# Attention with two value rounds back to back, behind both maxima of their step

**Profile.** The page is one execution under the profiler, slowest core; times in us unless marked ns, Lnnn a source line. Parts: engine busy times, 40 slices in busy tenths (PEclk is TensorE's granted clock), DMA queues, the critical chain, the costliest instruction groups (busy, mean ns, idle before and its releaser), DMA issues.

```text
span 6110.9 us, 108145 instructions
## 1 busy us (share of the span) xinstructions
PE 5496.7 (90%) x30032; PEld 2150.9 (35%) x30032; DVE 4603.6 (75%) x6380; ACT 3617.4 (59%) x4214; POOL 4926.9 (81%) x2397
## 2 busy tenths in 40 slices
PE   7999998787799999788779999988878999997896
PEld 2222222455222222245522222234553222222554
DVE  6888882897688888288768888828876888882887
ACT  4676665444476767545447676754544766665454
POOL 4999994798499999488849999948984999994888
PEclk9999999898899999989889999998988999998898
DMA  3000000000300000000030000000002000000000
GB/s 70 0 0 0 0 0 1 1 0 0 70 0 0 0 0 0 1 1 0 1 70 0 0 0 0 0 1 1 0 10 60 0 0 0 0 0 1 1 0 14
DMA packets 34769, 46.75 MB, mean 8 GB/s; under 512 B 5664, under 2 KB 30368, under 8 KB 34464
## 3 DMA queue, kind: packets, MB, share of 16 engines
q1 hardware_dynamic: 34592, 44.47, 3.2%
HBM read 10.63 MB, written 8.39 MB: 3 GB/s over the span
## 4 chain that ended last, share of the span: by engine, by line
PE 68%; DVE 13%; issue 10%; ACT 4%; POOL 2%; DMA 1%; SPq 1%; DVEq 0%; ACTq 0%; POOLq 0%
PE ps L472 20%; PE ps L447 16%; PE ps L457 13%; DVE arena L1242 4%; PE ps L676 3%; PE ps L713 3%; DVE arena L1136 3%; DVE arena L1266 3%; PE ps L600 2%; PE ps L490 2%; ACT ps L1005 1%; DVE ps L1257 1%; PE ps L630 1%; PE ps L574 1%; PE ps L585 1%
## 5 line engine op out<-in xcount | busy, mean ns | idle before, releaser
L1136 DVE TENSOR_REDUCE arena<-ps 128x1 f32<-128x512 f32 x3840 | 2477.7, 686 | 543.0 <-PE ps L447 541.1
L903 ACT ACTIVATE arena<-ps 128x1024 f32<-128x1024 f32 x2048 | 2080.9, 1024 | 1080.8 <-PE ps L457 1046.0
L1374 POOL TENSOR_TENSOR arena<-arena 128x1024 f32<-128x1024 f32 x640 | 1509.2, 2358 | 312.9 <-ACT arena L903 210.6
L1378 POOL TENSOR_TENSOR arena<-arena 128x1024 f32<-128x1024 f32 x640 | 1550.2, 2422 | 50.1
L472 PE MATMUL ps<-arena 128*32 128x512 f32 x8192 | 1489.2, 605 | 38.6 <-POOL arena L1378 38.6
L475 PE MATMUL ps<-arena,cst 128*32 128x512 f32 x2816 | 1471.4, 605 | 0.0
L447 PE MATMUL ps<-arena 96*128 (+1 forms) x3840 | 1386.0, 384 | 24.0 <-DVEq L1155 21.4
L457 PE MATMUL ps<-arena 98*128 (+1 forms) x4096 | 1229.6, 382 | 8.9 <-ACT arena L903 5.1
L1416 POOL TENSOR_TENSOR arena<-arena 128x1024 f32<-128x1024 f32 x440 | 837.0, 1924 | 196.2 <-DVE ps L1257 191.2
L447 PEld LDWEIGHTS ps<-arena 96*128 (+1 forms) x3840 | 369.4, 96 | 1450.2 <-issue 587.0
L1005 ACT ACTIVATE ps<-ps 128x1024 f32<-128x1024 f32 x448 | 431.2, 1006 | 668.2 <-PE ps L676 667.9
(11 more groups left out here) (127 smaller groups left out, 4764.7 us busy)
## 6 DMA issues: line engine op xcount, KB each, us to landing
arena<-arena SPq DMA_DIRECT2D x192, 128.0 KB, 3.5
x<-x_in SPq DMA_DIRECT2D x16, 512.0 KB, 7.8
out<-arena SPq DMA_DIRECT2D x16, 512.0 KB, 7.1
arena<-arena SPq DMA_DIRECT2D x256, 1.0 KB
cst<-consts_in SPq DMA_DIRECT2D x1, 2000.5 KB, 8.3
arena<-raw_in SPq DMA_DIRECT2D x1, 192.0 KB, 8.3
```

The lines of the kernel that those rows point to most:

```text
L903: nc.scalar.activation(p32[:, u % NB, :], src, ACT.Exp, scale=SCALE).then_inc(s_p32, 1)
L1136: nc.vector.tensor_reduce(mx[:, m:m + 1], ps[:, bank, :], AX.X, ALU.max).then_inc(s_red, 1)
L1374: nc.gpsimd.tensor_tensor(acc[:, g % ACCS, :], p32[:, u % NB, :], p32[:, (u + 1) % NB, :], ALU.add).then_inc(s_pair, 1)
L1378: nc.gpsimd.tensor_tensor(acc[:, g % ACCS, :], acc[:, g % ACCS, :], p32[:, (u + 2) % NB, :], ALU.add).then_inc(s_acc, 1)
```

**Starting point.**

| | us |
|---|---|
| median of 3 runs | 6126.16 |
| lowest, highest | 6111.8, 6127.14 |
| profiled execution, its own time | 6112.47 |
| its span | 6110.9 |
| TensorE matmul busy | 5496.7 (90%) |
| GpSimd busy | 4926.9 (81%) |
| VectorE busy | 4603.6 (75%) |
| ScalarE busy | 3617.4 (59%) |
| L1136, row maxima, x3840 | 2477.7 |
| L472 and L475, the rounds | 1489.2 and 1471.4 |
| L447, score tiles for maxima, x3840 | 1386.0 |
| L457, scores, x4096 | 1229.6 |

**Task.**

```python
x_ln = layernorm(jnp.transpose(x, (0, 2, 3, 1)), ln1_w, ln1_b)
qkv = jnp.einsum('bhwc,oc->bohw', x_ln, qkv_w)
q, k, v = jnp.split(qkv, 3, axis=1)          # each to (b, 4 heads, 32, n), n = 64 * 64
scores = jnp.einsum('bhdn,bhdm->bhnm', q, k) * scale
attn = jax.nn.softmax(scores, axis=-1)
out = jnp.einsum('bhnm,bhdm->bhdn', attn, v)
out = jnp.einsum('bchw,oc->bohw', out.reshape(b, c, h, w), proj_w) + proj_b[None, :, None, None]
x = x + out
...                                           # layernorm, MLP with gelu, residual
x = _L1_conv_ref(x, ...)                      # 3x3 conv, 8-step scan, group norm, silu, residual
```

**Modification.** Every step now has two maxima, where steps 2 and 14 had three and step 11 and 15 one. The two rounds of a group stand in one step, 4, 7, 10, 13 of the tile and step 0 of the next one (where the fifth pair goes), and the lone eleventh round in step 1 of the next tile as before. Rounds stand behind both maxima of their step instead of behind the first. The number of buffers for group sums is three before and after; no instruction is added or taken away.

```diff
-MAXIMA = (2, 2, 3, 2, 2, 2, 2, 2, 2, 2, 2, 1, 2, 2, 3, 1)
-ROUND_AT = {min(3 * (r // 2) + 3 + r % 2, UNITS + 1): r for r in range(ROUNDS)}
+MAXIMA = (2,) * UNITS
+ROUNDS_AT = {min(3 * g + 4, UNITS + 1): [r for r in (2 * g, 2 * g + 1) if r < ROUNDS] for g in range(GROUPS_J)}
...
-                    if u == 3:
-                        pv_round(*late)
-                        late = None
-                    for n, m in enumerate(maxima_of(u)):
+                    for m in maxima_of(u):
                         if has_max:
                             max_tile(j + 2, m, head_base(j + 2), *in_ring(b, j, m, real))
-                        if n == 0 and late is not None:
-                            pv_round(*late)
+                    for one in late:
+                        pv_round(*one)
...
                     for u in range(2, UNITS):
-                        step(j, u, flags, (j, h, ROUND_AT[u]) if u in ROUND_AT else None)
+                        step(j, u, flags, [(j, h, r) for r in ROUNDS_AT.get(u, ())])
                     for u in range(2):
-                        late = (j, h, ROUND_AT[UNITS + u])
+                        late = [(j, h, r) for r in ROUNDS_AT[UNITS + u]]
                         if behind is None:
-                            pv_round(*late)
+                            for one in late:
+                                pv_round(*one)
                         else:
                             step(j + 1, u, behind, late)
```

More of the change, by code:

```diff
@@ L502, in _, with step @@
                     scores(0, u, 0)
-                def step(j, u, flags, late=None):
+                def step(j, u, flags, late=()):
                     first, has_next, has_max = flags
```

**Forecast.** TensorE was taken to bound attention (busy 297.9 of 300 us). Five stretches summed to about 29.5 us a tile, +1.6 to +1.9 in 120 tiles, about +190 us: 6310 us, range 6190 to 6400.

**After the run.** Run time went up by 4.7%.

The changed kernel takes 6404.22 us (median of 4 runs, 6398.34 to 6411.1), the kernel before 6119.25 us beside it: ratio 1.0466, 95% interval 1.0445 to 1.0487, 285 us slower. The forecast was 6310 us with a range of 6190 to 6400.

A forecast was written before the change was run, and what follows sets the result against it.

The forecast's parts named there:

- a hole between the maxima: Around a pair of rounds TensorE spends 2.64 us between maxima, while VectorE has at most three tiles left, 1.94 us.
- the ring of three banks: Three PSUM banks hold the next six maxima: the sixth waits for the third's reduction, 2.45 us behind the first.
- Two rounds together save 0.19 us of switching.: On TensorE two rounds back to back cost about 2.0 instead of 2.2 us, five times a tile: 122 us saved.
- Three plain steps become 5.1 us.: Three steps with a pair of rounds take about 5.1 us instead of 4.81, through waits for PSUM banks.
- The scaling makes three steps 5.85 us.: Where VectorE also scales the sums (0.79 us), three steps take about 5.85 us.
- The four steps at the tile's border, with the lone round and the turned maximum, are 7.85 us.: At the tile's border, four steps with the pair, lone round and turned maximum take 7.85 us.
- The projected head makes three steps 5.8 us.: Where VectorE adds a head, three steps take about 5.85 us; the forecast's sum enters 5.8.
- The sum, 29.5 us, 1.6 to 1.9 us above before.: A tile takes about 29.5 us, +1.6 to +1.9 in 120 of 128 tiles, so about +190 us.
- The other side: VectorE's backlog covers the hole and 6005 us come out.: VectorE's backlog covers the hole, no bank holds TensorE, all saved switches come through: about 6005 us; faster had 0.12.
- The five terms: The stretches of steps summed for one tile: 5.1 + 5.85 + 5.8 + 5.1 + 7.85, given as about 29.5 us.

**Why the forecast had the side right and missed the size.**

The forecast said that the change takes a switch of the array out of each pair of rounds (122 us), but opens a hole between the maxima, after which the ring of three banks holds TensorE, and that the second outweighs the first. It gave 6310 us with a top of 6400; 6404.22 us were measured.

**The main cause** of the 285 us: with both rounds of a group in one place, behind both maxima, TensorE has no filler while VectorE reduces. VectorE is dry for 1.30 to 1.38 us at three of the five pairs of a tile, 1.54 and 0.85 at the other two (idle ahead of its reductions 948.9 us in all, 543.0 before). In the steps behind a pair TensorE needs 0.87 us for two scores and two maxima where VectorE's two reductions take about 1.2 (3.68 us for six), so TensorE stands for one of the ring's three banks. Its waits rise from 0.6 to 4.2 us a tile, against 1.2 us saved; 2.4 us net in 120 tiles that have maxima is 288 us.

VectorE has three other jobs in a tile, called errands here: it reads the turned (transposed) row of maxima, it scales the sums, and it adds a projected head to x. The runs bear out the parts:

- With the pair behind the first maximum of its step instead of behind both, so that two scores matmuls and one maximum leave the hole's way, the kernel took 6289.3 us (ratio 1.0258 to the kernel before). A plain stretch (three steps, from one pair to the next, with no errand in it) took 4.71 us instead of 4.98, and the one with the scaling 4.70 instead of 5.58; the plain one at the tile's end, 4.99 instead of 5.06, gained little.
- With the scaling given to GpSimd the kernel took 6337.76 us (1.0358), and with the turned maximum and the projection moved besides to where a pair follows at once 6261.49 us (1.0239). About half of the loss, then, comes from errands that TensorE no longer covers with a round.
- These two shares overlap, since a shorter hole made the scaling free too, and they weren't combined in one kernel.
- The even spread of maxima isn't the cause: alone, it took 6084.57 us (0.9938). What it is worth under the pairs wasn't measured.

The steps of the forecast, one by one:

- *Two rounds together save 0.19 us of switching.* Right, and a little more: 1.95 us a pair against 2.18 for two, 0.23 saved. The Trainium skill, "TensorEngine Tiling (Array Packing)", section "Key Properties", says that a change of tiling mode drains the array; the 0.09 us ahead of each round and 0.12 behind its last pass agree with that.
- *Three plain steps become 5.1 us.* Measured 4.98 and 5.06. The size was right, its make-up partly not: the trace has 0.28 us of ring wait in steps 4 to 7, and 0.14 us ahead of the third scores behind the pair, which the forecast had nothing for. They start 0.14 us behind the end of an exponential that could only start after the pair (ScalarE idle 1.18 us there), which is taken for their cause. Reductions of half the width left this 0.14 in place and took the 0.28 away.

```profile
627.78 1.02 ACT L901 ACTIVATE arena<-ps 128x1024 f32<-128x1024 f32 x1 [1.18 <-PE ps L457]
...
628.94 0.60 PE L457 MATMUL ps<-arena 98*128 x2
```

- *The scaling makes three steps 5.85 us.* Measured 5.58.
- *The four steps at the tile's border, with the lone round and the turned maximum, are 7.85 us.* Measured 7.85. The forecast gave no parts for it, so how much of the agreement is luck can't be told; the trace has 6.7 us of work and 1.15 of waits, nearly all of them at the turned maximum.
- *The projected head makes three steps 5.8 us.* This term failed: 6.52 measured. The forecast names VectorE's addition alone, about 0.7 us on top of 5.1, but TensorE's own work in these steps is 5.42 us already, with 0.85 for the projection's matmuls, and the waits are 1.10. The addition frees its bank only at 640.67 (639.92 plus 0.75); the second maximum of step 12 waits 0.60 us for that, and what follows comes 0.36 us late. Over 120 tiles the 0.7 us are 86 us. The terms that were too large give back more than half of it: all five come to 29.99 us measured.
- *The sum, 29.5 us, 1.6 to 1.9 us above before.* This is the step that failed outright. The five terms add up to 29.7, and 29.7 less the 27.5 of before is 2.2, not 1.6 to 1.9; times 120 that is 264 us and about 6390 us. Measured were 29.99 less 27.6, 2.4 us a tile. The forecast of 6310 us (+190) goes by the wrong difference.
- *The other side: VectorE's backlog covers the hole and 6005 us come out.* It didn't; VectorE stood idle 0.85 to 1.54 us at every pair.

Of the explanations made after the result, two fell. That slow reductions are all of it: with reductions that read only half of each score tile the changed kernel still took 6301.22 us, 259 us above the kernel before with the same cut. That uncovered errands are all of it: with one taken off VectorE and two covered, about 140 of the 285 us came back. Not taken apart by a run are two waits that the trace puts down to issue, 0.30 us behind the scores of a new tile's first step and the 0.36 us behind the projection's wait, and what the empty place of the ring behind the turned maximum and the projection costs.

**What to carry to other kernels.**

An engine's order should put its independent work between the pieces that feed another engine through few buffers; here, gathering it saved switches (1.2 us a tile) and lost the overlap (3.6 us). Before moving such filler, list the consumer's other duties and what covers each of them: here most of each was waited out where nothing did. Where a time is summed up stretch by stretch, count in each the waiting engine's own work as well as its waits, and add the terms twice.

**What was not expected of the hardware.**

The scaling, a VectorE multiplication of two SBUF tensors (96x512), took 0.68 us in the changed kernel and 0.79 before it. It took 1.27 us with reductions of half the width, 2.80 with the old spread of maxima under pairs, and 2.82 with the three errands moved. Each of the last four ended 0.54 or 0.55 us behind the end of the GpSimd addition that was under way when it came up: the 2.80 us began 0.09 us behind that addition's start. The next addition of GpSimd is longer for it in turn; the one that began beside the scaling at 634.10 in the changed kernel lasted 2.90 instead of 2.35 us. The Trainium skill, "SBUF — State Buffer", section "Who interferes with whom", says that a VectorE instruction with two SBUF inputs contends with a GpSimd instruction that reads SBUF, and that the order of issue decides which of the two blocks; the traces agree with it. With nothing but the old spread of maxima put back into the changed kernel, the time went from about 6400 to 6884.65 us, and 3.4 of the 4.1 us a tile lie in the steps of this collision and behind it.

TensorE's granted clock was 1.00 in attention before and after. With the three errands moved (6627.81 us), TensorE stood for 1.27 us, with 0.36 us of delay behind it, and the clock was then 0.50 (1.2 GHz) for 6.4 us, where a pass of a round took 0.86 instead of 0.43 us. With the old spread of maxima under pairs it was 0.59 in the mean for 3.3 us behind a stand of 2.82 us. In the changed kernel, waits of 0.70 and 0.71 us left it at 1.00 (2.4 GHz).
